# Masked attention layer: the attention output scaled in place in PSUM and split into high and low parts from there, by halves

### What is the reference?

```python
h = maximum(layernorm(x), 0)
q, k, v = heads(h @ Wq + bq), heads(h @ Wk + bk), heads(h @ Wv + bv)      # 16 heads of 32
scores = einsum('bhqd,bhkd->bhqk', q, k) / sqrt(32)
scores = where(adj[:, None] == 0, -inf, scores)
out = einsum('bhqk,bhkd->bhqd', softmax(scores), v)
x = x + out.reshape(b, s, 512) @ Wo + bo
```

### What was edited?

VectorE multiplies O by the reciprocal in place in the PSUM bank, at tile 5 of the following sweep in place of tile 6. ScalarE rounds each half of 512 queries from PSUM right after (tile 5), and VectorE makes each half's remainder from PSUM at tile 7; before, both ran once per unit on 1,024 columns of the SBUF tile `o_raw`, at tiles that differed from unit to unit, and by halves in the last unit alone. TensorE's first P·V product of the next sweep now waits for the remainder (`o_ready`), where it waited for the scaling (`o_scaled`). `o_raw` is gone; the high and low tiles have a fifth slot, which the first unit of every other graph uses, so that the writing doesn't wait for the projection of the graph before. The layer norm's shift is made by eight instructions on one column each in place of one on eight columns.

```diff
-RECIPROCAL_AT = 4
-SCALE_O_AT = 6
-O_HIGH_AT = [6, 17, 9, 6]
-O_LOW_AT = [7, 20, 14, 9]
+RECIPROCAL_AT, SCALE_O_AT, O_HIGH_AT, O_LOW_AT = 4, 5, 5, 7
...
-        oT_hi, oT_lo = sb("oT_hi", [P, DC, S], F16), sb("oT_lo", [P, DC, S], F16)
+        oT_hi, oT_lo = sb("oT_hi", [P, DC + 1, S], F16), sb("oT_lo", [P, DC + 1, S], F16)
-        o_raw = sb("o_raw", [P, S])
+        def o_slot(b, c):
+            return DC if c == 0 and b % 2 == 0 else c
...
                     if not very_first:
-                        pe.wait_ge(s["o_scaled"], V)
+                        pe.wait_ge(s["o_ready"], V)
...
-            def o_high(U, c, y_read):
-                act.wait_ge(s["o_scaled"], SWEEPS * (U + 1))
+            def o_high(b, c, half, y_read):
+                V = sweep_no(b, c, half)
+                act.wait_ge(s["o_scaled"], V + 1)
                 if y_read is not None:
                     act.wait_ge(s["chunk_ready"], y_read)
-                nc.scalar.activation(oT_hi[:, c, :], o_raw[:], ACT.Identity, bias=b_up[:, 2, c:c + 1]).then_inc(s["o_hi_ready"], 1)
+                nc.scalar.activation(oT_hi[:, o_slot(b, c), half * HALF:(half + 1) * HALF], ps[:, BANK_O, :], ACT.Identity, bias=b_up[:, 2, c:c + 1])\
+                    .then_inc(s["o_hi_ready"], 1)
...
-                        if j == (LAST_O_HIGH_AT if last and up == UNITS - 1 else O_HIGH_AT[up]) and not (first and up == 0):
-                            y_read = chunk_no(ALL, (b, 1, "y", QT - 1)) + 1 if up == 1 and not first else None
-                            o_high(U - 1, (up - 1) % UNITS, y_read)
+                        if j == O_HIGH_AT and not (first and up == 0):
+                            o_high(*divmod(U - 1, UNITS), 1, None)
+                        if j == SWEEP + O_HIGH_AT:
+                            o_high(b, up, 0, chunk_no(ALL, (b, 1, "y", QT - 1)) + 1 if up == 1 and not first else None)
...
-                nc.vector.scalar_tensor_tensor(out=shift[:], in0=mv[:, :, 0], scalar=-1.0, in1=rstd[:], op0=ALU.mult, op1=ALU.mult)\
-                    .then_inc(s["shift_ready"], 1)
+                for t in range(QT):
+                    i = nc.vector.tensor_scalar(shift[:, t:t + 1], mv[:, t, 0:1], rstd[:, t:t + 1], -1.0, ALU.mult, ALU.mult)
+                i.then_inc(s["shift_ready"], 1)
 
             def scale_o(U, half):
-                V = U * SWEEPS + half
-                if half == 0 and not (isinstance(U, int) and U == 0):
-                    dve.wait_ge(s["o_ready"], U)
-                dve.wait_ge(s["rden_ready"], V + 1)
-                nc.vector.tensor_tensor(o_raw[:, half * HALF:(half + 1) * HALF], ps[:, BANK_O, :], rden[:], ALU.mult).then_inc(s["o_scaled"], 1)
+                dve.wait_ge(s["rden_ready"], U * SWEEPS + half + 1)
+                nc.vector.tensor_tensor(ps[:, BANK_O, :], ps[:, BANK_O, :], rden[:], ALU.mult).then_inc(s["o_scaled"], 1)
 
-            def o_low(U, c):
-                dve.wait_ge(s["o_hi_ready"], U + 1)
-                nc.vector.scalar_tensor_tensor(out=oT_lo[:, c, :], in0=o_raw[:], scalar=b_up[:, 2, c:c + 1], in1=oT_hi[:, c, :],
-                                               op0=ALU.add, op1=ALU.subtract).then_inc(s["o_ready"], 1)
-            def o_low_last(half):
...
+            def o_low(b, c, half):
+                dve.wait_ge(s["o_hi_ready"], sweep_no(b, c, half) + 1)
+                at_o = slice(half * HALF, (half + 1) * HALF)
+                nc.vector.scalar_tensor_tensor(out=oT_lo[:, o_slot(b, c), at_o], in0=ps[:, BANK_O, :], scalar=b_up[:, 2, c:c + 1],
+                                               in1=oT_hi[:, o_slot(b, c), at_o], op0=ALU.add, op1=ALU.subtract).then_inc(s["o_ready"], 1)
...
-                        if j == (LAST_O_LOW_AT if last and up == UNITS - 1 else O_LOW_AT[up]) and not (first and up == 0):
-                            o_low(U - 1, (up - 1) % UNITS)
+                        if j == O_LOW_AT and not (first and up == 0):
+                            o_low(*divmod(U - 1, UNITS), 1)
+                        if j == SWEEP + O_LOW_AT:
+                            o_low(b, up, 0)
```

More of the change, by code:

```diff
@@ L344 @@
 OUT_WEIGHTS_AT = (5, 8, 11, 14)
[L346 to L350, removed]
 EDGE_SLOTS = 4
@@ L537, in staging @@
             if n == 3:
-                return oT_lo[:].rearrange("p c s -> p (c s)").bitcast(F32).rearrange("p (c n) -> p c n", n=D)
+                return oT_lo[:, 0:DC, :].rearrange("p c s -> p (c s)").bitcast(F32).rearrange("p (c n) -> p c n", n=D)
             tile = ring[:, 4 * n:4 * n + 2, :] if n < 2 else acc[:, 0, :, :]
@@ L714, in chunk @@
                         pe.wait_ge(s["w_lo_ready"], 4)
-                        pe.wait_ge(s["o_ready"], UNITS * b)
+                        pe.wait_ge(s["o_ready"], SWEEPS * UNITS * b)
                     if kind == "n":
@@ L724, in chunk, with products @@
                         pe.wait_ge(s["low_ready"], QT + 4)
-                i = products(kind, t, (up + 1) % UNITS, piece, to, chunk_bank(this), x_in[:, t % X_SLOTS, :])
+                i = products(kind, t, (up + 1) % UNITS, piece, to, chunk_bank(this), x_in[:, t % X_SLOTS, :], b - 1)
                 if to == PIECES[kind]:
                     i.then_inc(s["chunk_ready"], 1)
-            def products(kind, t, hg, piece, to, bank, tile):
+            def products(kind, t, hg, piece, to, bank, tile, g=None):
                 cols = slice(hg * P, (hg + 1) * P)
@@ L750, in products @@
                         w, o = ((w_hi, oT_hi), (w_lo, oT_hi), (w_hi, oT_lo))[k]
-                        i = nc.tensor.matmul(bank, o[:, c, t * P:(t + 1) * P], w[WO][:, c, :], start=m == 0, stop=m == 3 * DC - 1)
+                        i = nc.tensor.matmul(bank, o[:, o_slot(g, c), t * P:(t + 1) * P], w[WO][:, c, :], start=m == 0, stop=m == 3 * DC - 1)
                 return i
@@ L791, in last_y @@
                     w, o = ((w_hi, oT_hi), (w_lo, oT_hi), (w_hi, oT_lo))[k]
-                    i = nc.tensor.matmul(bank, o[:, c, t * P:(t + 1) * P], w[WO][:, c, :], start=n == 0, stop=n == len(order) - 1)
+                    i = nc.tensor.matmul(bank, o[:, o_slot(B - 1, c), t * P:(t + 1) * P], w[WO][:, c, :], start=n == 0, stop=n == len(order) - 1)
                 return i
@@ L797, in last_y_run @@
                 if piece == 0:
-                    pe.wait_ge(s["o_ready"], B * UNITS if what == "y" else B * UNITS - 2)
+                    pe.wait_ge(s["o_ready"], SWEEPS * B * UNITS - 1 if what == "y" else SWEEPS * (B * UNITS - 2))
                     if n < 2:
@@ L805, in last_y_run @@
                 if what == "part" and to > 6:
-                    pe.wait_ge(s["o_ready"], B * UNITS - 1)
+                    pe.wait_ge(s["o_ready"], SWEEPS * (B * UNITS - 1))
                 i = last_y(what, t, piece, to, ps[:, BANK_M + (len(SEQUENCE) + n) % 2, :])
@@ L921, in _ @@
             last_y_run(QT - 1, "y", 3, 0, 3 * DC)
-            pe.wait_ge(s["o_ready"], UNITS * B + 1)
+            pe.wait_ge(s["o_ready"], SWEEPS * B * UNITS)
             for t in range(QT // 2, QT):
@@ L1004, in graph @@
                             weights_high(3)
-                        if j == (LAST_RECIPROCAL_AT if last and up == UNITS - 1 else RECIPROCAL_AT) and not (first and up == 0):
+                        if j == RECIPROCAL_AT and not (first and up == 0):
                             reciprocal(U * SWEEPS - 1)
-                        if j == SWEEP + (LAST_RECIPROCAL_AT if last and up == UNITS - 1 else RECIPROCAL_AT):
+                        if j == SWEEP + RECIPROCAL_AT:
                             reciprocal(U * SWEEPS)
-                        if last and up == UNITS - 1 and j == SWEEP + LAST_SCALE_O_AT + 1:
-                            o_high_last(0)
-                        if j == (LAST_O_HIGH_AT if last and up == UNITS - 1 else O_HIGH_AT[up]) and not (first and up == 0):
-                            y_read = chunk_no(ALL, (b, 1, "y", QT - 1)) + 1 if up == 1 and not first else None
-                            o_high(U - 1, (up - 1) % UNITS, y_read)
+                        if j == O_HIGH_AT and not (first and up == 0):
+                            o_high(*divmod(U - 1, UNITS), 1, None)
+                        if j == SWEEP + O_HIGH_AT:
+                            o_high(b, up, 0, chunk_no(ALL, (b, 1, "y", QT - 1)) + 1 if up == 1 and not first else None)
                         for c in HIGH_AT.get(U * TILES + j, ()):
@@ L1076, in _ @@
             reciprocal(U * SWEEPS + 1)
-            o_high_last(1)
+            o_high(B - 1, UNITS - 1, 1, None)
         @block.vector
@@ L1205, in graph @@
                             out_weights_low(OUT_WEIGHTS_AT.index(j))
-                        if j == (LAST_SCALE_O_AT if last and up == UNITS - 1 else SCALE_O_AT) and not (first and up == 0):
+                        if j == SCALE_O_AT and not (first and up == 0):
                             scale_o(U - 1, 1)
-                        if j == SWEEP + (LAST_SCALE_O_AT if last and up == UNITS - 1 else SCALE_O_AT):
```

(11 more changed lines are left out.)

### What did one profiled run look like?

One profiled execution on the slowest core, in us unless ns is written; L12 is line 12 of the kernel. 1 busy time (PEld: TensorE's weight loads), 2 busy tenths in 40 slices (PEclk: granted clock), 3 DMA queues, 4 the chain that ended last, 5 costly groups with the idle time before them and its releaser, 6 DMA issues.

```text
span 1907.8 us, 34754 instructions
## 1 busy us (share of the span) xinstructions
PE 1803.0 (95%) x13360; PEld 769.1 (40%) x13360; DVE 1535.1 (80%) x1588; ACT 1480.9 (78%) x1772; POOL 1639.2 (86%) x763
## 2 busy tenths in 40 slices
PE   6889999999998999989999899999999999999986
PEld 4333444344443443444444444434434344344322
DVE  7797887878878887878877788788887878878776
ACT  5877897688966988669876798767887688977763
POOL 1987999789997999979999799997999879999873
PEclk9999999999999999999999999999999999999999
DMA  7645565646746457455664457555466455654411
GB/s 253 174 106 128 150 160 144 160 106 155 183 111 172 118 157 185 110 140 144 166 167 124 125 137 190 146 138 139 130 168 167 129 132 143 167 148 119 102 48 46
DMA packets 176697, 271.12 MB, mean 142 GB/s; under 512 B 19856, under 2 KB 118288, under 8 KB 168592
## 3 DMA queue, kind: packets, MB, share of 16 engines
q1 hardware_dynamic: 166736, 203.50, 36.5%
q0 software_dynamic: 8928, 65.02, 17.7%
q10 hardware_dynamic: 864, 0.34, 0.1%
HBM read 153.43 MB, written 50.33 MB: 107 GB/s over the span
## 4 chain that ended last, share of the span: by engine, by line
PE 65%; DVE 10%; DMA 9%; issue 8%; ACT 4%; POOL 3%; SPq 1%; DVEq 0%; POOLq 0%; ACTq 0%
PE ps L782 18%; PE ps L769 17%; PE ps L737 12%; DVE ring L1096 7%; PE ps L751 7%; PE ps L821 5%; PE ps L744 4%; DMA out<-x_in 4%; POOL acc L1320 3%; DMA k_stack<-k_parts 2%; ACT ring L932 2%; DMA acc<-ring 2%; PE ps L733 1%; PE ps L792 1%; DMA x_in<-x 1%
## 5 line engine op out<-in xcount | busy, mean ns | idle before, releaser
L1096 DVE SCALAR_TENSOR_TENSOR ring<-mask,ps 128x1024 f32<-128x1024 uint8 x1024 | 1208.1, 1214 | 302.2 <-PE ps L769 275.9
L932 ACT ACTIVATE ring<-ring 128x1024 f32<-128x1024 f32 x1024 | 1065.7, 1053 | 321.0 <-DVE ring L1096 304.9
L1320 POOL TENSOR_TENSOR acc<-acc,ring 128x1024 f32<-128x1024 f32 x380 | 908.7, 2424 | 9.3 <-ACT ring L932 9.3
L1320 POOL TENSOR_TENSOR acc<-ring 128x1024 f32<-128x1024 f32 x252 | 605.8, 2431 | 178.8 <-ACT ring L932 129.1
L769 PE MATMUL ps<-q_stack,k_stack 128*128 128x512 f16 x2048 | 609.1, 384 | 61.1 <-DVE ring L1096 31.8
L782 PE MATMUL ps<-ring,v_sb 128*32 128x512 f32 x4096 | 480.2, 597 | 1.1 <-DVE o_raw L1150 1.1
L769 PEld LDWEIGHTS ps<-q_stack,k_stack 128*128 128x128 f16 x2048 | 161.2, 98 | 380.2 <-DVE ring L1096 139.2
L782 PEld LDWEIGHTS ps<-ring,v_sb 128*32 128x32 f32 x4096 | 120.6, 110 | 286.7 <-issue 253.0
L821 PE MATMUL ps<-acc,ones 128*32 128x512 f32 x1008 | 133.8, 602 | 2.1 <-POOL acc L1320 1.2
L744 PE MATMUL ps<-wv_hi,hT_hi 128*128 128x128 f16 x1008 | 101.8, 222 | 6.7 <-DVE q_part L1112 6.7
L744 PE MATMUL ps<-wv_hi,hT_lo 128*128 128x128 f16 x1008 | 101.3, 221 | 0.0
(11 more groups left out here) (95 smaller groups left out, 1549.4 us busy)
## 6 DMA issues: line engine op xcount, KB each, us to landing
acc<-ring POOLq DMA_DIRECT2D x62, 1024.0 KB, 9.4
x_in<-x SPq DMA_DIRECT2D x172, 256.0 KB, 3.5
edges<-adjT SPq DMA_DIRECT2D x128, 256.0 KB, 4.2
q_stack<-q_parts SPq DMA_DIRECT2D x256, 128.0 KB, 3.3
k_stack<-k_parts SPq DMA_DIRECT2D x256, 128.0 KB, 3.5
q_parts<-q_part SPq DMA_DIRECT2D x128, 128.0 KB, 1.9
k_parts<-k_part SPq DMA_DIRECT2D x128, 128.0 KB, 2.4
out<-x_in SPq DMA_DIRECT2D x60, 256.0 KB, 3.1
```

The source lines that it names most:

```text
L932: nc.scalar.activation(tile, tile, ACT.Exp, scale=SCALE / UP / UP).then_inc(s["prob_ready"], 1)
L1096: nc.vector.scalar_tensor_tensor(out=ring[:, slot_of(V, kt, pair), :].rearrange("p (a n) -> p a n", n=HALF), in0=mask[:, kt:kt + 1, half * ...
L1320: nc.gpsimd.tensor_tensor(acc[:, group, pair, :], first_of, ring[:, slot_of(V, kt, pair), :], ALU.add).then_inc(s["sum_done"], 1)
```

### What were the times without the change?

| | |
|---|---|
| median of 3 runs | 1911.52 us (1909.65 to 1941.34) |
| the profiled execution's own time, its span | 1910.11 us, 1907.8 us |
| TensorE matmul busy | 1803.0 us (95%) |
| VectorE busy | 1535.1 us (80%) |
| ScalarE busy | 1480.9 us (78%) |
| GpSimd busy | 1639.2 us (86%) |
| chain that ended last, by engine | PE 65%, DVE 10%, DMA 9%, issue 8%, ACT 4%, POOL 3% |

### Faster or slower?

Faster: a run takes 1.1% less time than it did.

The kernel after the change takes 1898.51 us (median of 8 runs, 1891.51 to 1902.05); the kernel before took 1921.62 us beside it (median of 8 runs, 1907.39 to 1941.34). The ratio is 0.9894, with a 95% interval of 0.9856 to 0.9932: about 20 us (13 to 28) less. In a second comparison it was 0.9922 (0.9893 to 0.9952). Both ratios are of runs in the fast state alone: they leave out the kernel before's run of 1941.34 us and, in the second comparison, three of its runs of 1931 to 1941 us, so the medians of all runs lie further apart than the ratios say. The profiled execution after took 1899.5 us, with a span of 1897.2 us, 10.6 us under the span before.

What follows compares the result with a forecast made beforehand. The prediction took TensorE (95% busy) as the bound, VectorE close behind. It summed 1911.5 - 7.7 - 6 + 3 as 1895 us, then put the likeliest at 1899 us, range 1884 to 1914.

Steps and rivals of the forecast that it cites:

- a little higher: Whole kernel: likeliest time put at 1899 us, above the sum of 1895, since the freed VectorE time may be hidden altogether.
- Something slows the SBUF-only form; from PSUM it takes 0.74 us wherever it stands: O's low half: from SBUF alone 1.90 us on average for 1,024 columns; reading PSUM, 0.74 us for 512 anywhere.
- The end gives back 7.7 us: Last unit: one 512-column subtraction of 8.40 us, with TensorE standing until it ended, falls to 0.74; 7.7 us saved.
- The other units give half of VectorE's 13 us, 6 us: Other 31 units: VectorE falls from 58.9 to 46 us; it holds TensorE part of the time, half counted, 6 us.
- The chain before the O bank is free costs 3 us: Each sweep: scale, round and split now precede freeing the O bank; 0.05 us each over 63 sweeps, 3 us added.
- ScalarE's rounding in two halves and the shift instructions are off the path: ScalarE's rounding by halves and the eight small shift instructions: claimed off the path, with no time counted for them.
- Against a slower kernel: the first P·V waits for most of a subtraction in each sweep, 1948 us: Each sweep: late rounding and subtraction delay the first P·V, 63 x 0.7 = 44 us; over 2% slower given 0.03.

### Why the time came out as forecast, while the way there was only half right

**The main cause.** The kernel is faster because the low part of O (its float16 remainder) is no longer made from two inputs in SBUF, where VectorE's subtraction could be held up by GpSimd's additions. Before, such a subtraction of 1,024 columns took between 1.28 us and 9.14 us; after, with one input in PSUM, all 64 of 512 columns take 0.74 to 0.75 us. With the old order of work kept, and a reduction over the same columns, with one SBUF input, in the subtraction's place from the second graph on, the kernel took 1896.07 us against 1917.41 (ratio 0.99, 0.9863 to 0.9937), the gain of the whole change (0.9894 and 0.9922 in two comparisons). With the new order kept and O put back in SBUF it took 1983.08 us against 1913.09 of the kernel before. So the new order of the work (halves, earlier tiles, the fifth slot) gives no gain by itself; it goes with reading O in PSUM.

**The size.** The forecast was 1899 us and the median 1898.51 us. That they agree so closely is luck. The forecast counted from 1911.5 us, the median of three runs, where the median of eight was 1921.62 us; its gain of 12.5 us was too small, as the two comparisons measured 20 and 15 us, with intervals of 13 to 28 and 9 to 21 us. And its sum was added up wrongly: 1911.5 - 7.7 - 6 + 3 is 1900.8 us and not 1895, so the step from there to "a little higher" went in fact 1.8 us lower.

- *Something slows the SBUF-only form; from PSUM it takes 0.74 us wherever it stands.* Right: 0.745 us on average, also while four GpSimd additions run. The Trainium skill, page "SBUF — State Buffer", section "Who interferes with whom", states that a VectorE instruction with two SBUF inputs contends with a GpSimd instruction that reads SBUF, and one with at most one such input does not, outside the 2-port modes. By that rule the change removes the collision, and the traces agree: 9.14 us with two SBUF inputs, 0.745 us with one.
- *The end gives back 7.7 us.* This step failed in two ways. The 8.40 us remainder was taken as a fixed part of the end; in a second trace of the same kernel the remainder there took 1.63 us, and two in mid-kernel took 9.14 us instead, each with 8.4 us on the path. With the change made in the last unit alone, nothing was gained (ratio 1.0012, 0.998 to 1.0045; that run had the wait told next as well). And in the last unit the first P·V product stands at tile 6, not at tile 8 as in the other sweeps, so it came ahead of the remainder at tile 7: TensorE waited 2.92 us, and the 16 matmul instructions behind the wait took 3.64 us where such a group takes 1.92 us, with a granted clock of 0.69 in the mean of that stretch, so part of it at 1.2 and not 2.4 GHz. From the last unit's first scaling to the end of the span 45.85 us became 40.25 us, 5.6 us less in place of 7.7. In second traces, the kernel before without a long wait at the end took 38.26 us there, and the kernel after 38.83 us, with the same wait of TensorE but a granted clock of 1.00 behind it. So where no long wait falls in the end, the new form costs 0.6 to 2.0 us there.
- *The other units give half of VectorE's 13 us, 6 us.* The size can't be refuted, but the term averaged waits that are either short or very long. The long ones cost 8.1 to 8.8 us each, and the term reckoned with none of them in mid-kernel. One, two and two of them were in the three traces with remainders made the old way (the kernel before twice, and the one with the last unit alone changed), 14 us on average if those three stand for all. What else was gained from the first sweep's scaling to the last unit's first one, with the long waits taken off, is 1.8 to 8.7 us, by which two traces of the kernel after and which of these three are compared. With the 0.6 to 2.0 us lost at the end this comes to about 14 to 22 us, an estimate that fits the 20 and 15 us measured.
- *The chain before the O bank is free costs 3 us.* The total came out near, but not as told, a little in each of 63 sweeps: weight loads stood 13.9 us in all behind a remainder, in 24 cases, but the matmuls themselves waited for one a single time, the 2.92 us in the last unit, with the slower group behind it in that trace. In one sweep in mid-kernel the remainder was over 0.46 us before the first P·V product.
- *ScalarE's rounding in two halves and the shift instructions are off the path.* ScalarE's busy time rose by 8.9 us, and the shift instructions took 7.4 us where they took 1.1. No run tried either by itself; the old order with the old shift and without the collisions took 1896.07 us, 4.3 us less than the kernel after beside it, so what they cost stays open within a few us.
- *Against a slower kernel: the first P·V waits for most of a subtraction in each sweep, 1948 us.* A wait of the matmuls for the remainder came in the last sweep alone.

**What stays open.** The start differs from run to run, whatever the kernel: the first scaling stood between 72.2 and 78.5 us in the traces, and 3.1 us of the 10.6 us between the first two spans had come about before it. Why one execution lets the subtraction in after one GpSimd addition and another holds it until all four are done was not tried. The count of long waits rests on three traces. Why the same wait of TensorE in the last unit was followed by a lower clock in one trace of the kernel after and not in the other is open too.

### What carries over to other kernels?

When one group of equal instructions has a mean far above its shortest, look at the longest single ones, and at what another engine does during them, before the mean is multiplied by the count; take a second trace of the same kernel, since a wait that looks like a fixed part of the end may be a draw. Where GpSimd works in long runs, keep VectorE's two-input instructions to one input in PSUM, even at the cost of more and shorter instructions. When a buffer is freed later than before, look for the one place where the consumer comes earlier than elsewhere (here the last sweep, where TensorE waited 2.92 us).

### What did the runs show of the hardware that was not expected?

- A VectorE instruction with two SBUF inputs did not only wait for the GpSimd instruction under way. With the same instructions around it, it got in after one addition (2.19 us) or waited until four back-to-back additions were done (9.14 us, which ended 1.1 us after them).
- GpSimd loses too: the four additions took 10.34 us when the subtraction came in between, and 9.31 to 9.38 us when it did not. Over the whole kernel GpSimd's busy time fell by 25.4 us with the same program, and by 21.9 us with the old order and the remainders' second SBUF input taken away.
- A small VectorE instruction was caught as well: one of 4 columns with a constant, in the last unit. In each of the seven traces a GpSimd addition began 0.02 to 0.03 us after it, and it ended 0.03 us after that addition: it took 2.40 us where the addition was one of 1,024 columns (below, in the kernel after), and 1.32 to 1.34 us in the six others, where it was one of 512.

```profile
1853.49 2.40 DVE L1169 TENSOR_SCALAR limits<-limits 128x4 f32<-128x4 f32 x1
1853.51 4.66 POOL L1303 TENSOR_TENSOR acc<-ring 128x1024 f32<-128x1024 f32 x2
```
